# The gate's logits made tile by tile beside attention instead of in a stage of their own

## The edit

Each batch's x2 stays in SBUF (`x2_keep`) as well as going to DRAM. A tile's mean and variance are taken as soon as its sum is made. For the first three batches, heads 4 to 11 of the next batch each take one tile: VectorE normalises it behind step 4, the chunk "xt" (two transposes) joins step 6 and the chunk "gate" (the product with Wg) step 9. The last batch's output gets three more steps, and each tile's transposes and product come two and three steps behind its projection. ScalarE takes the square roots of the variances in `put_out`. The second block no longer loads x2 and has no gate stage; its b1 load comes first, `EARLY` goes from 8 to 6, and b2 is loaded at once. VectorE no longer waits in `put_out` for the stores to land.

```diff
+GATED_FROM = 4
+TURN_PLACE, GATE_PLACE = (6, 3), (9, 3)
+RSTD_STEP, NORM_STEP = 3, 4
+
+def gated_beside(h):
+    b, t = h // H - 1, h % H - GATED_FROM
+    return (b, t) if b >= 0 and 0 <= t < NT else None
...
+    if gated_beside(h):
+        b, t = gated_beside(h)
+        made[TURN_PLACE[0]][TURN_PLACE[1]] = ("xt", b, t)
+        made[GATE_PLACE[0]][GATE_PLACE[1]] = ("gate", b, t)
...
+def output_chunks(b):
+    steps = []
+    for t in range(NT + 3 if b == B - 1 else NT):
+        step = [("out", b, t)] if t < NT else []
+        if b == B - 1:
+            step += [("xt", b, t - 2)] if 0 <= t - 2 < NT else []
+            step += [("gate", b, t - 3)] if t >= 3 else []
+        steps.append(step)
+    return steps
...
+            def deviation(b, t):                                     # ScalarE, in put_out
+                n = b * NT + t
+                act.wait_ge(x2_aggregated, n + 1)
+                nc.scalar.activation(x2_std[:, n:n + 1], gate.mean_var[:, n, 1:2], ACT.Sqrt, bias=eps_col[:, :])\
+                    .then_inc(x2_std_ready, 1)
...
+                elif kind == "xt":                                   # VectorE
+                    dve.wait_ge(aux_full, number + 1)
+                    nc.vector.tensor_copy(g_cols[chunk[2] % 2][:, :, :].rearrange("p k t -> p (k t)"), bank[:, 0:D])\
+                        .then_inc(aux_done, 1)
+                elif kind == "gate":
+                    dve.wait_ge(aux_full, number + 1)
+                    nc.vector.tensor_tensor(out=gate.logits[:, g * NT + chunk[2], :], in0=bank[:, 0:E],
+                                            in1=gate.bg_all[:, :], op=ALU.add).then_inc(aux_done, 1)
...
+                    nc.vector.tensor_tensor(out=x2_keep[:, t, :], in0=bank[:, 0:D], in1=x_res[t % 2][:, :],
+                                            op=ALU.add).then_inc(aux_done, 1)
+                    dve.wait_ge(aux_done, number + 1)
+                    nc.vector.bn_stats(x2_stats[:, t, :], x2_keep[:, t, :]).then_inc(x2_step, 1)
+                    dve.wait_ge(x2_step, g * NT + t + 1)
+                    nc.vector.bn_aggr(gate.mean_var[:, g * NT + t, :], x2_stats[:, t, :]).then_inc(x2_aggregated, 1)
...
+            def normalise_rows(b, t):
+                n = b * NT + t
+                dve.wait_ge(x2_rstd_ready, n + 1)
+                nc.vector.tensor_scalar(g_rows[t % 2][:, :], x2_keep[:, t, :], gate.mean_var[:, n, 0:1],
+                                        gate.rstd[:, n:n + 1], ALU.subtract, ALU.mult).then_inc(g_rows_ready, 1)
...
-                for i in range(2):
-                    dve.wait_ge(x2_stored[i], 16 * (b + 1) * (NT // 2))
-                    dve.sem_inc(dve_turns, 1)
...
+                elif kind == "xt":                                   # TensorE
+                    pe.wait_ge(g_rows_ready, g * NT + chunk[2] + 1)
+                    for k in range(KD):
+                        last = nc.tensor.transpose(bank[:, k * P:k * P + P], g_rows[chunk[2] % 2][:, k * P:k * P + P],
+                                                   ident[:, :])
+                elif kind == "gate":
+                    pe.wait_ge(aux_done, NUMBER["xt", g, chunk[2]] + 1)
+                    last = summed(bank[:, 0:E], [(g_cols[chunk[2] % 2][:, k, :], gate.wg[:, k, :]) for k in range(KD)])
...
-        EARLY = 8
+        EARLY = 6
...
-            for b in range(B):
-                sp.dma_start(x2_all[:, b * NT:b * NT + NT, :], x2_tiles[b]).then_inc(x2_loaded[b], 16)
...
-            for i in range(TT // GROUP // 2):                        # ScalarE's part of the gate stage
-                for par in range(2):
-                    g = 2 * i + par
-                    act.wait_ge(g_turned, g + 1)
-                    act.wait_ge(g_logits, g + 1)
-                    nc.scalar.activation(z_cols[par][:, :, :, :].rearrange("p t k c -> p (t k c)"), up[par][:, :],
-                                         ACT.Copy).then_inc(g_cols, 1)
-                if i < EARLY // 2 - 1:
-                    for n in range(2 * i + 2, 2 * i + 4):
-                        high_weights(n)
             act.wait_ge(shifted, 1)
             nc.scalar.activation(work[1][:, :, :], work[0][:, :, :], ACT.Exp).then_inc(powers, 1)
+            for n in range(2, EARLY):
+                high_weights(n)
             act.wait_ge(meta_ready, 1)
```

More of the change, by code:

```diff
@@ L2 @@
 from concourse import mybir
+from collections import namedtuple
 from contextlib import ExitStack
@@ L108, in chunks_beside @@
     made = [[next(left[kind]) if kind else None for kind in step] for step in STEPS]
-    return [[c if c and is_wanted(c) else None for c in step] for step in made]
+    made = [[c if c and is_wanted(c) else None for c in step] for step in made]
+    if gated_beside(h):
+        b, t = gated_beside(h)
+        made[TURN_PLACE[0]][TURN_PLACE[1]] = ("xt", b, t)
+        made[GATE_PLACE[0]][GATE_PLACE[1]] = ("gate", b, t)
+    return made
 def outputs_behind(h):
@@ L128, in in_order @@
         if outputs_behind(h) is not None:
-            yield from (("out", outputs_behind(h), t) for t in range(NT))
+            for step in output_chunks(outputs_behind(h)):
+                yield from step
 NUMBER = {chunk: n for n, chunk in enumerate(in_order())}
@@ L147, in reached, with attention @@
         return self.start + self.n
-def attention(nc, x, ctx_in, ln, Wq, Wkv, Wout, x2_dram, x2_stats, zx_high, early_loads):
+Gate = namedtuple("Gate", "Wg bg wg bg_all logits mean_var rstd")
+def attention(nc, x, ctx_in, ln, Wq, Wkv, Wout, x2_dram, gate, zx_high, early_loads):
     x_rows = x.rearrange("b (t p) d -> b p t d", p=P)
@@ L204, in attention @@
         x_res = [sb(f"x_res{i}", [P, D], F32) for i in range(2)]
-        x2_tile = [sb(f"x2_tile{i}", [P, D], F32) for i in range(2)]
+        x2_keep = sb("x2_keep", [P, NT, D], F32)
+        x2_stats = sb("x2_stats", [P, NT, STATS], F32)
+        x2_std = sb("x2_std", [P, TT], F32)
+        g_rows = [sb(f"g_rows{i}", [P, D], F32) for i in range(2)]
+        g_cols = [sb(f"g_cols{i}", [P, KD, P], F32) for i in range(2)]
         stats = sb("stats", [P, NT, STATS], F32)
@@ L221, in attention @@
         pool_turns = sem("pool_turns")
-        dve_turns = sem("dve_turns")
         ident_ready = sem("ident_ready")
@@ L261, in attention @@
         x2_stored = [sem(f"x2_stored{i}") for i in range(2)]
+        gate_loaded = sem("gate_loaded")
+        x2_step = sem("x2_step")
+        x2_aggregated = sem("x2_aggregated")
+        x2_std_ready = sem("x2_std_ready")
+        x2_rstd_ready = sem("x2_rstd_ready")
+        g_rows_ready = sem("g_rows_ready")
         def group_of(group):
@@ L365, in _ @@
                                  weights[b + 2]).then_inc(w_loaded[b], 16)
+            sp.dma_start(gate.wg[:, :, :], gate.Wg.rearrange("(k p) e -> p k e", p=P)).then_inc(gate_loaded, 16)
+            sp.dma_start(gate.bg_all[:, :], gate.bg.rearrange("(o e) -> o e", o=1).to_broadcast([P, E]))\
+                .then_inc(gate_loaded, 16)
             def arrange(g):
@@ L407, in store @@
                     sp.wait_ge(aux_done, NUMBER["out", b, t] + 1)
-                    sp.dma_start(x2_rows[b, t], x2_tile[t % 2][:, :]).then_inc(x2_stored[t % 2], 16)
+                    sp.dma_start(x2_rows[b, t], x2_keep[:, t, :]).then_inc(x2_stored[t % 2], 16)
                 for t in range(NT):
@@ L540, in head @@
                         high_half(of, jj)
-            def put_out(b):
[L543 to L547, removed]
+            def deviation(b, t):
[3 more added lines that the diff above has]
+                    .then_inc(x2_std_ready, 1)
+            def put_out(b):
+                for t in range(NT + 2):
+                    if t < NT:
+                        act.wait_ge(att_turned, b * NT + t + 1)
+                        act.sem_inc(act_turns, 1)
+                        nc.scalar.activation(att_cols[0][t % 2][:, :, :].rearrange("p k t -> p (k t)"), acc[:, :],
+                                             ACT.Copy).then_inc(att_high, 1)
+                    if t >= 2:
+                        deviation(b, t - 2)
             for j in range(AHEAD):
@@ L668, in consume @@
                                                 negate=True).then_inc(max_ready, 1)
-                else:
+                elif kind == "turn":
                     dve.wait_ge(aux_full, number + 1)
@@ L672, in consume, with inverse @@
                     nc.vector.tensor_copy(max_row[g % 2][:, :], bank[0:NT, 0:P]).then_inc(aux_done, 1)
+                elif kind == "xt":
[6 more added lines that the diff above has]
+                                            in1=gate.bg_all[:, :], op=ALU.add).then_inc(aux_done, 1)
+                else:
+                    t = chunk[2]
+                    dve.wait_ge(aux_full, number + 1)
+                    dve.wait_ge(res_loaded[t % 2], 16 * (g * (NT // 2) + t // 2 + 1))
+                    at_least(dve, x2_stored[t % 2], 16 * g * (NT // 2))
```

(167 more changed lines are left out.)

## What the kernel has to compute

```python
def _layernorm(x, axis=-1, eps=1e-05): ...          # no scale, no shift

# attention: queries from _layernorm(x); keys and values from the context and the same rows, 1178 keys
x = x + _L0_xattn_ref(ctx_1024, _layernorm(x, axis=-1), ln_m_g, ln_m_b, ln_l_g, ln_l_b, Wq, Wkv, Wout)
x = x + _L0_ffn_ref(_layernorm(x, axis=-1), Wg, bg, W1, b1, W2, b2)

def _L0_ffn_ref(x, Wg, bg, W1, b1, W2, b2):
    gate_logits = jnp.einsum('btd,de->bte', x, Wg) + bg
    gate_scores = jax.nn.softmax(gate_logits, axis=-1)
    top1_idx = jnp.argmax(gate_scores, axis=-1)
    top1_mask = jax.nn.one_hot(top1_idx, NUM_EXPERTS, dtype=x.dtype)
    top1_weight = jnp.sum(gate_scores * top1_mask, axis=-1, keepdims=True)
    h = jax.nn.silu(jnp.einsum('btd,edh->bteh', x, W1) + b1)
    o = jnp.einsum('bteh,ehd->bted', h, W2) + b2
    return jnp.sum(o * top1_mask[..., None], axis=2) * top1_weight
```

## Where the time went without the edit

| | |
|---|---|
| median of 3 runs | 2271.29 us (2262.73 to 2271.71) |
| the profiled execution's own time | 2265.58 us |
| its span | 2263.9 us |
| TensorE busy | 2065.2 us, 91% of the span |
| VectorE, ScalarE, GpSimd busy | 69%, 66%, 61% |
| mean granted TensorE clock | 0.96 of full speed |

### One profiled run, no edit

How to read it: one execution, slowest core, us unless ns; L and a number is a source line. 1 busy time by engine, 2 the same in 40 slices (tenths; PEclk the granted TensorE clock), 3 DMA queues, 4 the chain that set the end, 5 groups by cost and what they waited for, 6 DMA issues and landing times. The chain is left out here.

```text
span 2263.9 us, 63565 instructions
## 1 busy us (share of the span) xinstructions
PE 2065.2 (91%) x25812; PEld 1424.2 (63%) x25812; DVE 1573.2 (69%) x2969; ACT 1492.2 (66%) x1815; POOL 1384.3 (61%) x759
## 2 busy tenths in 40 slices
PE   2799999999999999999999999999999975589997
PEld 2266666667666666676666666766666665567775
DVE  7677787775787777767777776677777733564443
ACT  5277777774777777747777776577777834275554
POOL 2177777772777777727777775477777725153332
PEclk9699999999999999999999999999999985799999
DMA  4112111111111111111111111111111216141110
GB/s 160 32 32 43 37 33 33 40 37 52 38 33 33 43 34 36 37 49 33 39 37 38 33 33 41 50 37 38 33 33 43 65 33 197 55 144 34 37 39 23
DMA packets 94609, 108.43 MB, mean 48 GB/s; under 512 B 38242, under 2 KB 64534, under 8 KB 94198
## 3 DMA queue, kind: packets, MB, share of 16 engines
q1 hardware_dynamic: 90581, 95.05, 17.0%
q0 software_dynamic: 3744, 9.31, 1.3%
HBM read 40.39 MB, written 9.31 MB: 22 GB/s over the span
## 5 line engine op out<-in xcount | busy, mean ns | idle before, releaser
L455 POOL TENSOR_TENSOR probs_split<-probs,probs_split 128x1024 f16<-128x1024 f32 x576 | 1222.0, 2131 | 551.2 <-ACT probs_split L532 545.2
L525 ACT ACTIVATE probs<-score 128x1024 f32<-128x1024 f32 (+1 forms) x640 | 656.4, 1026 | 397.5 <-PE score L768 390.9
L657 DVE TENSOR_REDUCE max_parts<-aux 128x1 f32<-128x512 f32 x1024 | 683.0, 688 | 101.1 <-PE aux L768 88.7
L532 ACT ACTIVATE probs_split<-score 128x1024 f16<-128x1024 f32 (+1 forms) x640 | 653.0, 1020 | 0.0
L845 PE MATMUL acc<-values,probs_split 128*128 128x65 f16 x5120 | 554.0, 193 | 4.5 <-POOL probs_split L455 4.3
L849 PE MATMUL acc<-values,probs_split 128*128 128x64 f16 x4608 | 519.2, 194 | 0.0
L850 PE MATMUL acc<-values,probs_split 128*128 128x65 f16 x4608 | 517.1, 192 | 0.0
L845 PEld LDWEIGHTS acc<-values,probs_split 128*128 128x128 f16 x5120 | 463.5, 97 | 59.4 <-POOL probs_split L455 7.2
L768 PE MATMUL aux<-k_high,q_both 128*128 128x512 f16 (+1 forms) x1536 | 462.2, 335 | 35.7 <-DVE values L653 17.5
L768 PE MATMUL score<-q_both,k_high 128*128 128x512 f16 (+1 forms) x1280 | 485.8, 380 | 3.7 <-ACT probs_split L532 2.3
L768 PE MATMUL score<-q_max,k_low 65*128 65x512 f16 (+1 forms) x1280 | 488.6, 382 | 0.0
(11 more groups left out here) (171 smaller groups left out, 2383.6 us busy)
## 6 DMA issues: line engine op xcount, KB each, us to landing
k_high<-raw SPq DMA_DIRECT2D x128, 147.2 KB, 2.5
q_both<-raw SPq DMA_DIRECT2D x128, 128.0 KB, 2.4
zx_high<-in_L_ffn_W SPq DMA_DIRECT2D x16, 1024.0 KB, 5.3
k_low<-raw SPq DMA_DIRECT2D x64, 147.2 KB, 2.4
q_max<-raw SPq DMA_DIRECT2D x64, 128.0 KB, 2.4
att_rows<-in_x SPq DMA_DIRECT2D x4, 1024.0 KB, 8.0
x_res<-in_x SPq DMA_DIRECT2D x32, 128.0 KB, 2.2
x<-x_tile SPq DMA_DIRECT2D x32, 128.0 KB, 1.7
```

What stands on the lines that cost most here:

```text
L455: nc.gpsimd.tensor_tensor(out=low[0:r, :], in0=prob(h, j)[0:r, :], in1=high[0:r, :], op=ALU.subtract)\
L525: nc.scalar.activation(prob(h, j)[0:r, :], score[j % 2][0:r, :], ACT.Exp, scale=SCALE)\
L532: nc.scalar.activation(halves(h, j)[0][0:r, :], score[j % 2][0:r, :], ACT.Exp, scale=SCALE)\
L657: nc.vector.tensor_reduce(max_parts[g % 2][:, t, c:c + 1], bank[:, :], AX.X, ALU.max)\
```

## Forecast, written ahead of the run

TensorE was taken to set the pace beside the heads, one serial chain after the last batch. Sum: 2271 - 50 (gate stage) + 2 (weight halves) + 1 (expert steps) + 16 (tiles, square roots) = 2240 us, range 2224 to 2256.

## On the chip

New time over old: 0.9933, so faster.

The changed kernel took 2252.15 us (median of 4 runs, 2250.7 to 2253.5) beside 2270.03 us for the kernel before (the three runs above and one more): by the medians 18 us or 0.8% less. The ratio estimated from the runs is 0.9933, with a 95% interval of 0.9912 to 0.9954, which is 10 to 20 us. The two profiled executions took 2265.58 and 2253.5 us, so the traces account for 12 us of span (2263.9 to 2251.7) and not for 18.

A forecast was written before the change was run, and what follows sets the result against it.

The forecast's parts named there:

- routing keeps its 27 us: After the logits are ready: routing was to take 27 us as before (1930.24 to 1957.29).
- GpSimd's weight halves beside it: Beside the routing: six weight halves at 4.08 us each on GpSimd must end before the first gather, 2 us lost.
- The gain where the gate stage stood: After the last batch: logits ready some 15 us after x2 instead of 65, without reload and gate stage; 50 us gained.
- TensorE's work beside the heads: Beside the heads: 24 gated tiles add 0.6 us each on TensorE, 15 us, little of it hidden.
- the square roots: Behind three outputs: a square root's table changes cost 1 us in all.
- The gathers and experts: Expert steps: two more weight halves fall into them, 1 us added.
- The fall to the other side: Tiles stall TensorE's queue 1.5 us each (36 us), weight halves hold the first gather: about 2284 us; slower given 0.02.
- the weight halves holding the first gather 10 us longer: Before the gathers, in the about 2284 us case: weight halves delay the first gather a further 10 us.

## Review

### Why the prediction was right on the side and the range, and wrong in the routing

The prediction said that removing the reload and the gate stage (65 us) and gating the tiles beside other work would take the kernel from 2271 to 2240 us, range 2224 to 2256. It took 2252.15. The side and most terms were right. One step failed, "routing keeps its 27 us", with 2 us allowed for GpSimd's weight halves beside it: they cost 21.8 us, because each of six GpSimd subtractions held up one VectorE instruction of the routing. In the traces the gain is 12.2 us where 31 were predicted, and this term alone is 20 us off. That the range still held the result was in part luck: its upper end left 16 us for a miss, and this step missed by 20. The gain that the traces show, taken from the 2271 us of the sum, would have ended at 2259 us, outside the range; the medians show 6 us more gain than the traces, and no term accounts for them. With eight subtractions beside the routing instead of six the kernel took 2256.69 us, just outside the range.

- **The gain where the gate stage stood: right.** Predicted 50 us. In the traces x2's last statistics come 5.3 us later, measured from the end of the last head, and the routing starts 8.7 us behind them instead of 65.4: 51.4 us gained. The sum had put 14.5 us for the two together, and they took 14.0.
- **TensorE's work beside the heads: right.** The prediction put 24 tiles at 0.6 us, paid nearly in full because TensorE was busy 422 of 435 us there, and 1 us for the square roots. The heads and their outputs took 14.2 us more in the traces (11.5 to 13.0 in three other kernels with the same heads), and with the 24 tiles alone left out (the last batch's logits copied into their places) the kernel took 2238.06 us, 14 less. A head with a tile is 0.5 us longer, and the rest of the 14 lies in single heads that are up to a microsecond longer still. The product and the two transposes occupy 0.72 us of TensorE's timeline (0.47 and 0.25), so about 0.2 of it is hidden. The 0.6 was half of what the gate stage's rows show, on the ground that they ran at half clock; the granted clock there (1887.8 to 1898.0 us) was indeed 0.50.
- **The routing: the step that failed, and the main cause of the size.** The prediction kept the routing at 27.2 us because the VectorE instructions do not change, and saw in GpSimd's low halves only work that must end before the first gather, worth 2 us. They cost 21.8 us in another way: before, the routing ran with GpSimd idle (the low halves lay beside the gate stage), and now six subtractions of 4.1 us run beside it. Each one holds up one VectorE instruction that works from SBUF until the subtraction ends. Six instructions that took 0.16 to 0.43 us in the kernel before took 3.4 to 4.3, together 21.7 us too much. With these subtractions taken off GpSimd (ScalarE wrote plain copies in their place) and the loads left in, the same 63 instructions took 24.6 us instead of 46.3, the routing 28.0 instead of 49.1 and the kernel 2229.26 us. With four and eight subtractions the routing took 41.5 and 56.2 us. The weight loads are not the cause: without the subtractions they moved 222 GB/s beside the routing instead of 145, and the routing was short. The Trainium skill states such a hold in "SBUF — State Buffer", section "Who interferes with whom": the engine that issues first holds the shared port pair for its whole instruction, and the other "fully blocks", if VectorE's instruction has two SBUF inputs or is a copy or tensor_scalar in its two-port mode. The trace agrees: a copy of 8 elements waits 3.6 us, while the reduction that opens the routing, inside a subtraction too, takes its usual 0.41 us; the page lists that operation as never contending on this chip.
- **The row was in sight.** The trace of before has the same thing in the gate stage: eight normalisings, of a tile each, took 2.67 us while GpSimd was idle, 5.09 and 6.44 us beside its subtractions. From that trace:

```profile
1886.41 2.67 DVE L1254 TENSOR_SCALAR z_groups<-x_all,e_mean_var,e_rstd 128x256 f32<-128x256 f32 x8
...
1910.12 6.44 DVE L1254 TENSOR_SCALAR z_groups<-x_all,e_mean_var,e_rstd 128x256 f32<-128x256 f32 x8 [1.61 <-PE up L1445]
...
1910.56 4.23 POOL L1127 TENSOR_TENSOR w<-zx_high,w 128x2048 f16<-128x2048 f32 x1 [0.73 <-ACT w L1166]
```

That stage was being removed, so it was read as a cost that goes, and not as one that moves to whatever comes to lie beside the same GpSimd work.

- **The gathers and experts: right.** Predicted +1 us for two more low halves in the expert steps, measured +1.7. But `EARLY`, the number of weight halves made before the gathers, could not have been lowered freely: with 4 instead of 6 the routing is 7.6 us shorter, yet the kernel took 2249.27 us, 3 less, since TensorE then waits twice in the expert steps, 3.4 us each time, for the next expert's low half.
- **The fall to the other side** named stalls in TensorE's in-order queue of 1.5 us a tile. They did not come: half a microsecond a tile is less than TensorE's own instructions for it, and the few longer heads add about 2 us in all. Its other half, the weight halves holding the first gather 10 us longer, had the culprit right and the path wrong: the last subtraction ended 17.8 us before the first gather could begin, and what delayed the gathers was the stretched VectorE chain before them.

### What to carry to other kernels

When a stage is removed, list what ran beside it on the other engines and ask what that work will lie beside now; here the freed 51 us brought six GpSimd subtractions onto a serial VectorE chain and gave 22 back. A long GpSimd instruction with SBUF operands beside a chain of short VectorE instructions can cost nearly its whole length each time, here 3.4 to 3.8 of 4.1 us, however short the instruction that meets it. In the trace this shows as one tiny instruction with a duration that has nothing to do with its size and ends with another engine's.

### What the runs showed of the hardware that had not been expected

- The length of the VectorE instruction makes no difference to the price. In the run with eight subtractions a copy of 2 elements took 3.94 us, 3.8 more than without one, and an operation on 1248 elements a partition took 5.29 instead of 1.46 us, again 3.8 more.
- The price is nearly one-sided. The subtractions that lengthen VectorE's part of the routing by 22 us take 4.05 to 4.09 us in the changed kernel, and the first two 8.25 together; the mean in the kernel before was 4.083. Where a subtraction began while a VectorE instruction with two SBUF inputs was running (0.07 us after its start, in the run with eight), it took 4.25 us; whether the 0.2 us more are its wait for that instruction is open.
- The first instructions behind the start of a subtraction can still pass: in the changed kernel two copies that began 0.0 and 0.2 us after the start of a subtraction in the trace took their usual 0.17 and 0.15 us, and the next instruction was the one held. Whether the trace puts the start of the subtraction too early or the hold begins late is open.
- DMA traffic of 222 GB/s into SBUF left VectorE's routing untouched (24.57 us busy, as against 24.54 us in the kernel before at 48 GB/s).
